# Router logits from f16 halves, gate matmuls in f16 parts ahead of slot 0, and a new order for the hidden rows and the bias

## The diff under test

The logits: the router weights, times the norm weights and 2^10, are cut in a high and a low f16 half that stand side by side (`wgx`, 16 columns). The transposed rows are kept as two f16 halves too. ScalarE makes the high one and VectorE the low one. Sixteen f16 matmuls of 16 columns take the place of eight f32 ones of 8 columns, and two small sums join the halves. The transposes of a tile now stand after the sixth channel group.

The gates: each gate is cut in three exact f16 parts, and 20 f16 matmuls of 84 columns go ahead of the transposes of slot 0; small VectorE operations join the parts again. GpSimd no longer copies the one-hot rows to f32, and it starts the first gather after `slot_sb` alone is written.

The experts: the low and high half of the hidden rows of slot s are made at the end of the work on slot s, no longer at the start of the next, and ahead of the sum of slot s - 1. The bias times the gate is added to the gathered rows ahead of the down projection's end, and the down projection's result times the gate afterwards. `down` waits for this sum where it waited for the first of two passes. Three waits on conversions and bias loads move with it.

```diff
+PARTS = 3
+S_UP, P_UP = 2.0 ** 15, 2.0 ** 11
...
-            keys()
+            KEYS = keys()
...
-            pool.tensor_tensor(wg_sb[:, :, :], wg_sb[:, :, :], lnw_k[:, :].to_broadcast([P, KD, NE]), ALU.mult).then_inc(lnw_ready, 1)
+            pool.tensor_tensor(wg_sb[:, :, :], wg_sb[:, :, :], lnw_k[:, :].to_broadcast([P, KD, NE]), ALU.mult).then_inc(pool_k, 1)
+            pool.wait_ge(pool_k, KEYS + 1)
+            pool.tensor_scalar(wg_sb[:, :, :], wg_sb[:, :, :], W_UP, None, ALU.mult).then_inc(pool_k, 1)
+            pool.wait_ge(pool_k, KEYS + 2)
+            pool.tensor_copy(wgx[:, :, 0:NE], wg_sb[:, :, :]).then_inc(pool_k, 1)
+            pool.wait_ge(pool_k, KEYS + 3)
+            pool.tensor_tensor(wgx[:, :, NE:2 * NE], wg_sb[:, :, :], wgx[:, :, 0:NE], ALU.subtract).then_inc(lnw_ready, 1)
...
-            pool.wait_ge(slots_ready, 2)
             for u in range(2):
                 pool.wait_ge(xf_st[u], 16 * (NT // 2 + 1))
                 pool.wait_ge(x2_st[u], 16 * (NT // 2 + 1))
-            used = pool.value_load(toti[0:1, 2, NE - 1:NE], min_val=NE, max_val=SLOTS)
+            pool.wait_ge(slots_ready, 1)
...
             gather(0)
             gather(1)
-            pool.wait_ge(place_ready, TOPK * NT)
-            pool.tensor_copy(oh_row_f[:, :, :], oh_row[:, :, :]).then_inc(rowf_ready, 1)
+            pool.wait_ge(slots_ready, 2)
+            used = pool.value_load(toti[0:1, 2, NE - 1:NE], min_val=NE, max_val=SLOTS)
...
-                    act.activation(xft[:, 4 * b:4 * b + 4, :], ps[:, 4 + b, :].rearrange("p (k n) -> p k n", k=4), ACT.Copy).then_inc(xft_ready, 1)
+                    act.activation(xft[0][:, 4 * b:4 * b + 4, :], ps[:, 4 + b, :].rearrange("p (k n) -> p k n", k=4), ACT.Copy, scale=F_UP).then_inc(xft_ready, 1)
...
             def slot_act(s, e, slot, first, convert, very_first=False):
-                if not very_first:
-                    hidt_high(s - 1)
...
                 xgt_high(s + 1)
+                if very_first:
+                    hidt_high(s)
                 if convert:
-                    for c in range(0 if very_first else EARLY, FIRST):
+                    for c in range(0 if very_first else EARLY, FIRST - 1):
                         econv_act(act, e + 1, 1 - slot, c)
-                    if not very_first:
-                        act.wait_ge(g2_done, s)
+                if not very_first:
+                    hidt_high(s)
+                if convert:
+                    econv_act(act, e + 1, 1 - slot, FIRST - 1)
...
             def route(t):
...
-                pe.wait_ge(xft_ready, 2 * t + 2)
+                pe.wait_ge(xft_low, 2 * t + 2)
...
                 for k in range(KD):
-                    mm = pe.matmul(ps[:, 6, 0:NE], xft[:, k, :], wg_sb[:, k, :], start=(k == 0), stop=(k == KD - 1))
+                    for p in range(2):
+                        mm = pe.matmul(ps[:, 6, 0:2 * NE], xft[p][:, k, :], wgx[:, k, :], start=(k == 0 and p == 0), stop=(k == KD - 1 and p == 1))
                 mm.then_inc(lg_mm, 1)
...
-                mix(t, u, slice(0, KD - 1))
+                mix(t, u, slice(0, KD - 2))
...
                     route_turn(t - 1, 1 - u)
-                mix(t, u, slice(KD - 1, KD))
+                mix(t, u, slice(KD - 2, KD))
...
-                    pe.wait_ge(y_ready, s)
+                    pe.wait_ge(sum_ready, s)
...
-            turn_g(0)
-            pe.wait_ge(rowf_ready, 1)
             pe.wait_ge(ohg_ready, 1)
             for q in range(TOPK * NT):
-                mm = pe.matmul(ps[:, 6, 0:SLOTS + 1], oh_row_f[:, q, :], oh_gate[:, q, :], start=(q == 0), stop=(q == TOPK * NT - 1),
-                               skip_group_check=True)
+                mm = pe.matmul(ps[:, 6, 0:PARTS * (SLOTS + 1)], oh_row[:, q, :], oh_gate[:, q, :, :].rearrange("p a s -> p (a s)"), start=(q == 0),
+                               stop=(q == TOPK * NT - 1), skip_group_check=True)
             mm.then_inc(gate_mm, 1)
+            turn_g(0)
...
+            def xf_low(t):
+                for b in range(2):
+                    dve.wait_ge(xft_ready, 2 * t + b + 1)
+                    dve.scalar_tensor_tensor(xft[1][:, 4 * b:4 * b + 4, :], ps[:, 4 + b, :].rearrange("p (k n) -> p k n", k=4), F_UP,
+                                             xft[0][:, 4 * b:4 * b + 4, :], ALU.mult, ALU.subtract).then_inc(xft_low, 1)
+
             def mix(t, u, i, s):
                 n = turns(t, u, i, s)
+                if not (isinstance(t, int) and t == 0):
+                    xf_low(t - 1)
...
+            link(dve.tensor_scalar(wpart[:, :, :, 0], wts[:, :, :], S_UP, None, ALU.mult))
+            link(dve.scalar_tensor_tensor(wrest[:, 0, :, :], wts[:, :, :], S_UP, wpart[:, :, :, 0], ALU.mult, ALU.subtract))
+            link(dve.tensor_scalar(wpart[:, :, :, 1], wrest[:, 0, :, :], P_UP, None, ALU.mult))
+            link(dve.scalar_tensor_tensor(wrest[:, 1, :, :], wrest[:, 0, :, :], P_UP, wpart[:, :, :, 1], ALU.mult, ALU.subtract))
+            link(dve.tensor_scalar(wpart[:, :, :, 2], wrest[:, 1, :, :], P_UP, None, ALU.mult))
+            for q in range(PARTS):
+                for k in range(TOPK):
+                    ins = dve.tensor_tensor(oh_gate[:, NT * k:NT * k + NT, q, :], ones_k[:, k, :, :],
+                                            wpart[:, k, :, q].to_broadcast([P, NT, SLOTS + 1]), ALU.mult)
             ins.then_inc(ohg_ready, 1)
...
             def y_out(s, slot):
+                dve.wait_ge(acc_ld, 16 * s + 16)
+                dve.scalar_tensor_tensor(acc[:, :], eb[slot][:, 2 * F:], gate[:, ds(s, 1)], acc[:, :], ALU.mult, ALU.add).then_inc(y_ready, 1)
+                dve.wait_ge(y_ready, s + 1)
                 dve.wait_ge(g2_done, s + 1)
-                if not (isinstance(s, int) and s == 0):
-                    dve.wait_ge(sum_ready, s)
-                dve.scalar_tensor_tensor(y_sb[:, :], banks(4, 2), 1.0 / (G_UP * W_UP), eb[slot][:, 2 * F:], ALU.mult, ALU.add).then_inc(y_ready, 1)
-                dve.wait_ge(y_ready, s + 1)
-                dve.wait_ge(acc_ld, 16 * s + 16)
-                dve.scalar_tensor_tensor(acc[:, :], y_sb[:, :], gate[:, ds(s, 1)], acc[:, :], ALU.mult, ALU.add).then_inc(sum_ready, 1)
+                dve.scalar_tensor_tensor(acc[:, :], banks(4, 2), gate_up[:, ds(s, 1)], acc[:, :], ALU.mult, ALU.add).then_inc(sum_ready, 1)

             def slot_dve(s, e, slot, other, convert, very_first=False):

-                if not very_first:
-                    hidt_low(s - 1)
...
                 xgt_low(s + 1)
+                if very_first:
+                    hidt_low(s)
+                if convert:
+                    for c in range(0 if very_first else EARLY, FIRST - 1):
+                        econv_dve(dve, e + 1, 1 - slot, c)
                 if not very_first:
+                    hidt_low(s)
                     y_out(s - 1, other)
                 if convert:
-                    for c in range(0 if very_first else EARLY, FIRST):
-                        econv_dve(dve, e + 1, 1 - slot, c)
+                    econv_dve(dve, e + 1, 1 - slot, FIRST - 1)
```

## The computation

```python
xn = x * jax.lax.rsqrt(jnp.mean(x * x, axis=-1, keepdims=True) + eps) * ln_w
logits = xn @ Wg + bg                              # [1250, 8], f32
vals, idx = jax.lax.top_k(logits, 2)
topk_w = jax.nn.softmax(vals, axis=-1)
...
a = xf @ W1a_e + b1a_e
b = xf @ W1b_e + b1b_e
y = jax.nn.silu(a) * b @ W2_e + b2_e
acc = acc + w_e[:, None] * y
```

## Baseline

| | |
|---|---|
| median of three runs | 1229.26 us |
| the profiled execution's own time | 1229.94 us |
| its span in the profile | 1228.3 us |
| mean granted clock | 0.977 of full |
| PE busy | 1170.6 us, 95% |
| DVE busy | 782.8 us, 64% |
| ACT busy | 379.3 us, 31% |
| POOL busy | 204.7 us, 17% |
| PE waits for all sources, 680 us to the end | 27.9 us |

### One profiled run, no edit

The page is one execution under the profiler, slowest core; times in us unless marked ns, Lnnn a source line. Parts: engine busy times, 40 slices in busy tenths (PEclk is TensorE's granted clock), DMA queues, the critical chain, the costliest instruction groups (busy, mean ns, idle before and its releaser), DMA issues.

```text
span 1228.3 us, 19542 instructions
## 1 busy us (share of the span) xinstructions
PE 1170.6 (95%) x6593; PEld 639.2 (52%) x6594; DVE 782.8 (64%) x1353; ACT 379.3 (31%) x553; POOL 204.7 (17%) x181
## 2 busy tenths in 40 slices
PE   6999999999999999999999999489999999999994
PEld 3444565566555666644445555354444454454552
DVE  6874576657744787658885566537574855748532
ACT  5522232213222222223452222135252332523210
POOL 3400010000001211100003111013222232224310
PEclk9999999999999999999999999679999999999997
DMA  7301121212121444224446443269765847656221
GB/s 252 118 30 56 43 66 52 76 51 68 50 73 37 128 150 129 91 86 107 96 105 186 157 156 135 67 210 367 284 229 186 299 166 270 233 188 229 74 95 52
DMA packets 85453, 167.23 MB, mean 136 GB/s; under 512 B 31354, under 2 KB 32170, under 8 KB 85392
## 3 DMA queue, kind: packets, MB, share of 16 engines
q1 hardware_dynamic: 49648, 113.19, 27.5%
q0 software_dynamic: 13984, 48.00, 11.5%
q10 hardware_dynamic: 21760, 5.25, 2.3%
HBM read 128.76 MB, written 34.22 MB: 133 GB/s over the span
## 4 chain that ended last, share of the span: by engine, by line
PE 78%; DMA 8%; DVE 7%; issue 3%; ACT 2%; POOL 1%; ACTq 0%; DVEq 0%; SPq 0%; POOLq 0%
PE ps L299 23%; PE ps L302 23%; PE ps L300 23%; DMA xg<-xf_scratch,slot_sb 5%; PE ps L1013 3%; DMA acc<-out,slot_sb 1%; PE ps L1177 1%; PE ps L1220 1%; POOL xg L645 1%; DVE acc L1754 1%; DVE y_sb L1751 1%; PE ps L1167 1%; PE ps L1063 1%; PE ps L1257 1%; DMA stage_h<-in_W 1%
## 5 line engine op out<-in xcount | busy, mean ns | idle before, releaser
L299 PE MATMUL ps<-w,xt 128*128 128x512 f16 x480 | 182.7, 381 | 0.9 <-DVE q_s L1601 0.9
L300 PE MATMUL ps<-w,xt 128*128 128x512 f16 x480 | 182.4, 380 | 0.0
L302 PE MATMUL ps<-w,xt 128*128 128x512 f16 x480 | 182.4, 380 | 0.0
L299 PE MATMUL ps<-ew,xgt 128*128 128x512 f16 x368 | 141.2, 384 | 0.0
L300 PE MATMUL ps<-ew,xgt 128*128 128x512 f16 x368 | 141.2, 384 | 0.0
L302 PE MATMUL ps<-ew,xgt 128*128 128x512 f16 x368 | 110.8, 383 | 0.0
L299 PE MATMUL ps<-h,adj 128*128 128x342 f16 x300 | 88.9, 308 | 0.0
L300 PE MATMUL ps<-h,adj 128*128 128x342 f16 x300 | 88.7, 307 | 0.0
L897 ACT ACTIVATE ga<-ga 128x512 f32<-128x512 f32 x23 | 14.5, 630 | 217.2 <-DVE ga L1765 217.1
L1765 DVE SCALAR_TENSOR_TENSOR ga<-ps,eb 128x512 f32<-128x512 f32 x23 | 15.8, 689 | 96.7 <-PE ps L302 96.7
L302 PEld LDWEIGHTS ps<-w,xt 128*128 (+1 forms) x480 | 47.1, 98 | 57.1 <-issue 0.8
(11 more groups left out here) (271 smaller groups left out, 2264.6 us busy)
## 6 DMA issues: line engine op xcount, KB each, us to landing
est<-in_W1a SPq DMA_DIRECT2D x64, 256.0 KB, 5.8
est<-in_W1b SPq DMA_DIRECT2D x64, 256.0 KB, 7.3
est<-in_W SPq DMA_DIRECT2D x32, 512.0 KB, 4.3
stage<-in_wqkv SPq DMA_DIRECT2D x48, 256.0 KB, 2.8
cnt<-cnt_scratch POOLq DMA_DIRECT2D x10, 640.0 KB, 5.4
cnt_scratch<-cnt_sb POOLq DMA_DIRECT2D x26, 240.0 KB, 2.7
x_in<-in_x SPq DMA_DIRECT2D x10, 512.0 KB, 4.2
x<-in_x SPq DMA_DIRECT2D x10, 512.0 KB, 3.4
```

What stands on the lines that cost most here:

```text
L299: pe.matmul(o, lhs[0], rhs[n][0], start=first, stop=False, skip_group_check=True)
L300: pe.matmul(o, lhs[0], rhs[n][1], start=False, stop=False, skip_group_check=True)
L302: mm = pe.matmul(o, lhs[1], rhs[n][0], start=False, stop=last, skip_group_check=True)
```

## Timing with the edit

The kernel now needs 0.94% less time.

The changed kernel took 1218.64 us (median of four runs, 1216.72 to 1219.94), the kernel before 1229.80 us in the same measurement (four runs, 1228.84 to 1231.23). The ratio is 0.9906 with a 95% interval of 0.9893 to 0.9919: 11.2 us faster, against 10 us forecast, and inside the range of 1214.5 to 1224.5 us. The profiled execution took 1217.43 us, with a span of 1215.7 us.

What follows compares the result with a forecast made beforehand. TensorE, 95% busy, was taken to bound the kernel where the change acts. Loop logits 6.3, last tile 0.7 and gates 4, less 1 at the end, gave 10 us: 1219.3 us, range 1214.5 to 1224.5.

Steps and rivals of the forecast that it cites:

- TensorE bounds the loop: Mixing loop: TensorE, 95% busy in the kernel, has almost nothing idle ahead of its matmuls, so time removed comes off the end.
- The new low half of the transposed rows: Mixing loop: its making is covered by the two channel groups now behind the transposes.
- the router's term: Router logits in the mixing loop: nine tiles save about 0.7 us each, 6.3 us.
- One f16 matmul of 16 columns: Router logits: at most 0.083 us at the higher clock, estimated 0.06, about 1.0 us a tile for sixteen.
- the weight side: Router's f32 logits: with only 8 columns, the weight side sets the time of 16 records, 0.105 us each.
- The last tile's term: Last tile's logits: 3.59 to about 2.0 us, less a 0.7 us eviction and one small sum: net 0.7 us.
- The gates were predicted at 4 us: Before slot 0: f16 gate matmuls mostly under the gather; first expert matmul 811.05 to about 805, clock may return half; counted 4 us.
- The slots between first and last: Expert slots between first and last: the forecast's sum has no term for them.
- The way to a slower time named in the prediction: All 23 expert slots: VectorE's longer sums delay the down projection 0.7 us each, no f16 logit gain: 1241 us; slower, chance 0.03.
- The step that was named: Kernel's end: the last down projection waits for both 1.28 us passes over the sum, about 1 us lost.

## Afterwards

### Why the prediction was right, and where its terms were wrong

The main cause of the faster time is the router. Its f32 logit matmuls, which stood alone on TensorE once per tile in a loop that TensorE bounds, became f16 matmuls that take a quarter of the time (0.40 us for 1.69). With this part alone on the kernel before, the time fell from 1230.3 to 1216.8 us (ratio 0.9888, interval 0.9872 to 0.9905), by 13.5 us. Of these, 12.1 us were won ahead of the experts, and 1.7 us more came from a higher granted clock in slot 1, where the router part changes nothing. The gates add 4.8 us (1212.0 us with router and gates), and the expert part takes 6.6 us back (1218.6 us with all three).

The time, 1218.64 us, lies 0.7 us from the forecast of 1219.3, but partly because errors cancelled: the gain ahead of the experts was about twice as large as predicted, and most of the excess was lost again in a place where no loss was counted.

- That TensorE bounds the loop, so that its time there comes off the end, was right: the loop's period fell by 1.30 us, within 0.01 us of what the logits lost (1.69 - 0.40 = 1.29 us). The new low half of the transposed rows was covered, as predicted, for TensorE does not wait in the loop.
- The size of the router's term was wrong in both of its factors: nine tiles at 0.7 us, 6.3 us, were predicted for the loop, and eight at 1.29 us, 10.3 us, were won. The logits of the ninth stand behind the loop's last product, where TensorE next waits for the last tile's rows in any case, so their saving only made that wait longer. One f16 matmul of 16 columns was estimated at 0.06 us, from the placement matmuls, which VectorE paces at 0.165 us each and which say little about TensorE. It measured 25 ns at the full clock (0.40 us for 16). The Trainium skill, page "TensorE: Matmul & The Clock Gate", section "Back-to-back issue gap", gives about 25 ns as the floor of the gap for 1 to 64 columns; this trace agrees at the full clock.
- The f32 stream took 0.105 us for each of its 16 records at the full clock. At the lower clock it took 0.22 us a record with 8 columns (3.59 us for 16) and 0.21 us with 28 columns, in the gate matmuls (8.37 us for 40). So the columns did not set its time, as the prediction read; whether the weight side did, as it went on, no run shows. In f16, 16 loads of other weights did not keep the matmuls more than 25 ns apart.
- The last tile's term was too small: 0.7 us predicted, 2.1 us measured from its attention sum to the first count of ranks. The logits fell from 3.59 to 0.61 us, not to 2.0; 0.70 us of low half came on, as predicted.
- The gates were predicted at 4 us: a start of the experts 6 us earlier, and a part of it given back by the clock. (The prediction spoke of half, which would leave 3 us.) The first expert matmul came 6.9 us earlier, counted from the slot list (9.4 against 16.3 us), and the full clock came about 4 us after that start, where it took about 5 us before, so nothing was given back at that place. What the first slot now waits for is not the gather, as predicted, but the making of the three f16 gate parts on VectorE (TensorE waits 4.6 us for them). But router and gates together measured 1212.0 us against 1216.8 for the router alone, 4.8 us. One part of what is missing is the clock after all, one slot later: slot 1 took 17.85 us with the gates changed and 16.16 us with the router alone, for the same work, at granted clocks of 0.86 and 0.57 in two stretches that had 1.00 otherwise.
- The slots between first and last were counted as unchanged, and that was the step that failed: they took 380.1 us from the first to the last bias sum, against 376.2 before. TensorE's own work allows 16.85 us a slot, 370.7 for 22 intervals. At six changes of expert VectorE has 12 weight conversions of some 1.2 us each beside its usual work, nine of them in one interval, and falls behind. That interval grew from 19.06 to 19.98 us, and with the slot that follows it, 34.9 us in place of 34.0 to 34.5. The cause is the early order of the hidden rows: VectorE waits 2.87 us for ScalarE's high half, which itself waits for the down projection and the transposes on TensorE, before it can touch the sums and the conversions. With the hidden rows' order put back and the rest of the change kept, the interval is 17.66 us, the pair 33.7 us, twice 16.85, and the kernel takes 1205.65 us, 13.0 us less than the changed one.
- The way to a slower time named in the prediction, VectorE's sums holding back the down projection in all 23 slots, did not come: TensorE waited for the sum once, at the end. VectorE did hold back TensorE in the slots, but at six changes of expert only and by another path: it reaches the bias sums late, and TensorE then waits 0.3 us for the hidden rows and 0.5 us for the inputs of the next slot.
- At the end 1 us of loss was predicted and 3.4 us came. The step that was named came in its size: TensorE waits 4.1 us for the sum of the slot before, where it waited 3.1 us for the low half. What was left out is the chain behind this sum, the other 2.4 us. The changed kernel's last piece is no longer TensorE's: from the sum it goes by the store of the rows (4.35 us), the load of the next (3.93 us) and both passes of 1.3 us, as its chain shows:

```profile
1191.06 1.28 DVE acc L1775
...
1192.47 1.29 DVE acc L1778
...
1194.59 4.35 DMA out<-acc,slot_out
...
1199.20 3.93 DMA acc<-out,slot_sb
...
1203.25 1.30 DVE acc L1775
...
1204.66 1.29 DVE acc L1778
```

  The bias pass was meant to stand ahead of the down projection's end, but there it waits for the loaded rows and stands in the chain: the down projection ends by about 1200.9 us, and the rows land at 1203.1.
- The early bias was taken as neutral in the slots. It is a gain, if nothing stands ahead of it: with the hidden rows' order of before it brings 6.4 us (1212.0 to 1205.65 us), because its pass fills VectorE's wait for the down projection and the conversions start 1.4 us earlier. Behind the early hidden rows no gain is clear (1219.6 to 1218.6 us, with runs that overlap): the traces show 3.3 us less in the slots and 2.1 us more at the end. The two orders were changed together, and the one undid the other.

What stays open: with the hidden rows early and the two passes of before the kernel took 1219.6 us, 2.4 us above what was worked out. Its trace shows 6.6 us of waits for gathered rows, but no run takes them apart from the order. The hidden rows' order was put back on ScalarE and VectorE together, so no run parts the high half from the low one. Why the clock fell in slot 1 in all kernels but the one with the router alone was not tried either.

### What to carry to other kernels

When a small f32 product stands alone on the engine that bounds a loop, look at what its matmuls cost per record before looking at its columns: here 16 f32 records of 8 columns took 1.69 us, and 16 f16 matmuls of 16 columns, two halves joined, 0.40 us. Estimate the new cost from matmuls that TensorE itself paces; a stream that waits for another engine gives only a bound, and a loose one.

Work pulled forward on an engine is only early if its input is there: the early low half made VectorE stand 2.87 us in front of work that was ready. Fill such a wait with what depends on nothing, as the bias pass, and judge two orders one by one: here the early bias gained 6.4 us alone, and the early hidden rows beside it lost 13.0 us.

A saving in a loop counts only where it stands ahead of something that waits for it: of nine blocks of logits eight did, and the ninth's saving went into a wait.

### What the runs showed of the hardware that was not expected

- Sixteen f16 matmuls with 128x128 stationary operands that all differ and 16 columns each started 25 ns apart at 2.4 GHz and 28 ns apart at 1.2 GHz, so the halved clock cost them about a tenth. The rows show it: the 16 take 0.55 and 0.59 us together, and a single one lasts 0.17 us at either clock, which leaves 0.38 and 0.42 us for 15 gaps. (The 0.61 us for the last tile's logits hold the end of the last matmul; in the loop the next product overlaps it.) The f32 stream of 16 records took 1.69 us at 2.4 GHz and 3.59 us at 1.2 GHz, a factor of 2.1.

```profile
737.26 0.55 PE L1191 MATMUL ps<-wgx,xft 128*128 128x16 f16 x16
...
769.58 0.59 PE L1191 MATMUL ps<-wgx,xft 128*128 128x16 f16 x16 [1.41 <-DVE xft L1655]
```

- The same 2.8 us wait of TensorE in slot 1 was followed by 0.86 and 0.57 of the clock in one kernel and by the full clock in another, at 1.7 us difference. A gain of a few microseconds ahead of such a place can change by that much through this alone.
- The first gather's descriptors were issued 783.29 - 782.20 = 1.09 us after the slot list began to be written, against 1.69 us before (796.29 - 794.60), with the read of the slot count moved behind the first two gathers. In the trace the chain there now runs over the gates' parts on VectorE and not over the gather, so the earlier issue is not on it.
